# Routing marks in fp32 from VectorE and ScalarE, an expert table by a matmul, and weights loaded first

## The chip, the cores and the metric

The kernel runs on one core of a Trainium2 chip. A core has TensorE (PE, with weight loads shown apart as PEld), VectorE (DVE), ScalarE (ACT), GpSimd (POOL), SyncE (SP), and 16 DMA engines. The metric is device time in microseconds. The kernel before takes 1092.7 us, the median of three runs (1089.59 to 1093.67).

## The reference

Two layers work on `x`, 16 batches of 128 tokens of 256 numbers. Each adds a gated cross-attention and then a gated mixture of experts. The change touches only how the experts' tokens are sorted. Cut to that, with T = 2048 tokens:

```python
def _L0_ffn_ref(x, router_w, gate_w, up_w, down_w):       # E=16 experts, K=2 per token, F=96
    probs = softmax(x @ router_w)
    routing_weights, routing_idx = jax.lax.top_k(probs, K)
    routing_weights = routing_weights / jnp.sum(routing_weights, axis=-1, keepdims=True)
    h = silu(x @ gate_w[e]) * (x @ up_w[e])               # for each expert e
    return sum over the K chosen e of weight * (h @ down_w[e])

def _L1_ffn_ref(...):                                     # E=16, K=4, F=256, with biases
    logits = x @ router_weight.T + router_bias
    top_val, top_idx = jax.lax.top_k(logits, TOP_K)
    top_val = softmax(top_val)
    ...                                                   # gate and up clipped, gate * sigmoid(1.702 * gate)
    return sum over the K chosen e of score * (((up + 1) * glu) @ down_proj[e] + down_proj_bias[e])

x = x + tanh(g_xattn[0]) * attention0(layernorm(x), ctx);  x = x + tanh(g_ffn[0]) * _L0_ffn_ref(layernorm(x), ...)
x = x + tanh(g_xattn[1]) * attention1(layernorm(x), ctx);  x = x + tanh(g_ffn[1]) * _L1_ffn_ref(layernorm(x), ...)
```

## The kernel before

The program is six stages, one after the other: attention, routing and expert tiles of layer 0, then the same of layer 1. A stage is a block in which each engine runs its own list of instructions in the order in which it is written, with semaphores between the engines; a barrier stands between stages. [...]

A route (`route`, L1335) sorts the pairs of a token and a chosen expert by expert, each expert's rows padded to whole tiles of 128 rows: NT = 48 tiles in layer 0 (K = 2) and 80 in layer 1 (K = 4). The tile loop (`run_tiles`, L1570) then gathers the rows of a tile from DRAM, multiplies them with their expert's weights and scatters the results. It can't start before the route has ended.

A route does this, for NB = 16 blocks of 128 tokens:
- The rows are normalized (L115 on DVE), written to DRAM (L1389 on SP), and SP then starts the load of the experts' weights `wup` and `wdown` (L1390, L1391). SP runs its list in order, so these stand behind its wait for `xn`.
- Router loop: per block PE transposes `xn` (L1437), ACT copies the transpose out of PSUM (L1419), and PE multiplies it with the router matrix (L1453). Ahead of that product stands `stay_awake(1)`, a 512-column matmul whose result nobody reads (L1442).
- DVE takes the top K, the weights, and with PE's counts the first row of each expert (L1525, L1526), and from these `slot`, the row of each pair, split into `in_tile` and `in_row` (L1536 to L1539).
- Marks: per block and choice k, DVE writes two bf16 0/1 tables, `is_row` (128 columns, L1544) and `is_tile` (NT columns, L1545). ACT writes a copy of `is_tile` times the token's number in its block (L1425), POOL one times the number of the block and choice (L1410). PE contracts `is_row` with both copies into `psI` (L1471): for each row of each tile, which token and which block belong there. The marks have a ring of 8//K blocks, and DVE waits for PE before it writes over one.
- Expert table: DVE compares all tile numbers with all experts' ends on one partition and adds up (L1549, L1551, L1552).
- Tail: twelve short DVE instructions make from the two sums `target`, the row to scatter to, and `source`, the row to gather (L1555 to L1566).

## Time and profile before

| what | value |
|---|---|
| median of three runs | 1092.7 us (1089.59 to 1093.67) |
| profiled execution | 1096.41 us |
| its span | 1094.7 us |
| mean granted TensorE clock, share of full | 0.873 |
| PE, DVE busy | 781.3 us (71%), 752.2 us (69%) |
| ACT, POOL busy | 559.4 us (51%), 481.7 us (44%) |
| route of layer 0, of layer 1 | about 302 to 353 us, 741 to 811 us |

The span is what the profiler saw from the first to the last instruction of one execution; the execution's own time is a little longer. All times in the rows below count from the start of that span. In rows of instructions, "x" behind a group is how many instructions it holds, and the part in brackets is the idle time ahead of it and what ended it. The shares of busy time are means over six stages with different limits; a route takes 5 to 6 percent of the span each.

### The profile page before, as it was taken

To read this page: it belongs to the slowest core of one execution; us is meant where nothing else is said; L and a number is where in the kernel's file an instruction comes from. 1 tells how busy PE (TensorE), PEld (TensorE's weight loads), DVE (VectorE), ACT (ScalarE), POOL (GpSimd) and SP (SyncE) were. 2 spreads that over 40 slices of the span, in tenths; PEclk is the share of its full clock that TensorE was granted. 3 is DMA by queue.
4 is the path that set the end of the run, shared out by engine and by line. 5 is a ranking of instruction groups with operands and counts; after the bars stand their busy time and mean duration, and the time that the engine had idled before them with its cause. 6 is when DMAs were issued, how large, how long until landed. Compare 5 with 4: busy or idle time off the path is not lost. (4 is left out here: it accounts for less than half of the span.)

```text
span 1094.7 us, 20943 instructions
## 1 busy us (share of the span) xinstructions
PE 781.3 (71%) x6206; PEld 522.2 (48%) x6207; DVE 752.2 (69%) x2444; ACT 559.4 (51%) x1471; POOL 481.7 (44%) x591
## 2 busy tenths in 40 slices
PE   2698888888862866730578887756339999999950
PEld 1233333333251655520235454435228999999940
DVE  7988888887169212257747777735977888888868
ACT  2046666667522433334368888842126565566522
POOL 5634444430022777753203232212245666667634
PEclk9769999999785899985779999978559999999985
DMA  7857777651043333352000000004922222222339
GB/s 247 180 113 158 136 144 132 131 118 18 1 165 87 96 103 102 102 156 85 7 16 23 16 17 15 2 1 155 419 72 68 89 88 91 91 86 91 90 121 306
DMA packets 107032, 113.26 MB, mean 103 GB/s; under 512 B 10704, under 2 KB 97632, under 8 KB 106208
## 3 DMA queue, kind: packets, MB, share of 16 engines
q1 hardware_dynamic: 91056, 76.46, 26.0%
q0 software_dynamic: 12288, 33.57, 10.0%
q10 hardware_dynamic: 3616, 2.36, 0.9%
q8 instruction: 34, 0.56, 0.2%
q14 instruction: 38, 0.31, 0.1%
HBM read 76.12 MB, written 36.24 MB: 103 GB/s over the span
## 5 line engine op out<-in xcount | busy, mean ns | idle before, releaser
L495 ACT ACTIVATE a_E<-a_psB 128x512 f32<-128x512 f32 x256 | 145.6, 597 | 87.7 <-PE a_psB L685 76.0
L550 DVE TENSOR_REDUCE a_nm<-a_psA 128x2 f32<-128x512 f32 x256 | 165.7, 686 | 30.1 <-PE a_psA L655 29.1
L1884 PE MATMUL L_t_psG<-L_t_xT,L_t_wtile 128*128 128x128 f32 x1280 | 159.4, 278 | 1.7 <-ACT L_t_xT L1674 1.7
L1884 PEld LDWEIGHTS L_t_psG<-L_t_xT,L_t_wtile 128*128 128x128 f32 x1280 | 153.9, 193 | 12.6 <-issue 10.6
L1644 POOL DMA_INDIRECT L_results<-L_t_y,L_target x128 | 127.2, 994 | 72.3 <-DVE L_t_y L1813 51.5
L1638 POOL DMA_INDIRECT L_t_x<-L_normed,L_source x128 | 124.4, 972 | 58.0 <-PE L_t_psX L1872 27.8
L685 PE MATMUL a_psB<-a_qstk,a_kstk 60*128 60x256 bf16 x512 | 95.1, 284 | 19.1 <-ACT a_E L495 17.1
L655 PE MATMUL a_psA<-a_kstk,a_qstk 60*128 60x256 bf16 x512 | 99.7, 294 | 3.4 <-DMA a_kstk<-a_stack 2.3
L961 ACT ACTIVATE a_E<-a_S,a_nmax 128x128 f32<-128x128 f32 x256 | 98.7, 391 | 0.0
L1701 ACT ACTIVATE L_t_wtile<-L_wup 128x1024 f32 x80 | 83.5, 1045 | 22.0 <-issue 12.7
L701 PE MATMUL a_psND<-a_E,a_vpad 128*32 128x256 f32 x1024 | 85.9, 410 | 9.8 <-issue 9.2
L903 POOL TENSOR_TENSOR a_kexp<-a_kT,a_quarter 128x512 f32<-128x512 f32 x32 | 32.6, 1040 | 132.0 <-DVE a_kT L1048 132.0
L1907 PE MATMUL L_t_psY<-L_wdown,L_t_h 128*128 x320 | 82.6, 381 | 1.6 <-DVE L_t_y L1813 1.1
L1786 DVE TENSOR_TENSOR L_t_biased<-L_t_psG,L_up_bias 128x512 f32<-128x512 f32 x80 | 55.3, 691 | 33.3 <-PE L_t_psG L1884 32.5
L685 PEld LDWEIGHTS a_psB<-a_qstk,a_kstk 60*128 60x128 bf16 x512 | 31.2, 96 | 93.9 <-ACT a_E L495 60.0
L1778 DVE TENSOR_TENSOR L_t_glu<-L_t_psG,L_t_sig 128x96 f32<-128x96 f32 x48 | 12.4, 258 | 89.0 <-ACT L_t_sig L1686 89.0
L1674 ACT ACTIVATE L_t_xT<-L_t_psX 128x256 f32<-128x256 f32 x128 | 48.6, 380 | 43.8 <-PE L_t_psX L1872 43.4
L1066 DVE CUSTOM_DVE_ANT_0 a_S<-a_psS,a_maskb 128x128 f32<-128x128 f32 x256 | 56.5, 286 | 20.3 <-PE a_psS L1192 20.2
L1872 PE MATMUL L_t_psX<-ident,L_t_x 128*128 128x128 f32 x256 | 51.3, 283 | 18.1 <-DMA L_t_x<-L_normed,L_source 18.0
L1686 ACT ACTIVATE L_t_sig<-L_t_gate 128x256 f32<-128x256 f32 x80 | 33.4, 417 | 58.3 <-DVE L_t_gate L1790 58.3
L1907 PEld LDWEIGHTS L_t_psY<-L_wdown,L_t_h 128*128 128x128 f32 x320 | 54.5, 190 | 6.7 <-issue 2.6
L421 POOL TENSOR_TENSOR a_nmparts<-a_nm,a_zeros 128x32 bf16<-128x32 f32 x16 | 4.0, 251 | 120.6 <-DVE a_nm L550 120.4
(247 smaller groups left out, 1697.2 us busy)
## 6 DMA issues: line engine op xcount, KB each, us to landing
L_t_rows<-L_results SPq DMA_DIRECT2D x24, 512.0 KB, 4.8
a_stack<-a_hi SPq DMA_DIRECT2D x32, 192.0 KB, 2.6
a_qstk<-a_stack SPq DMA_DIRECT2D x32, 192.0 KB
a_kstk<-a_stack SPq DMA_DIRECT2D x32, 192.0 KB
a_stack<-a_mid SPq DMA_DIRECT2D x32, 128.0 KB, 2.6
L_normed<-L_r_xn SPq DMA_DIRECT2D x2, 2048.0 KB, 8.5
L_wdown<-in_L_down SPq DMA_DIRECT2D x1, 4096.0 KB, 35.0
L_wup<-in_L_up SPq DMA_DIRECT2D x1, 3072.0 KB, 17.2
```

The source lines that it names most:

```text
L495: nc.scalar.activation(E[:, c % 8], psB[c % 2][:], ACT.Exp, scale=SCALE0).then_inc(b_exp, 1)
L550: nc.vector.tensor_reduce(nm[:, v, tt, 4 * k + e:4 * k + e + 3:2], score_bank(b, c)[:], AX.X, ALU.max, negate=True).then_inc(a_max, 1)
L655: done = nc.tensor.matmul(score_bank(b, c)[:, x, :], qstk[r, b.u, p, tt * P:tt * P + P], kstk[r, b.u, p, :], start=True, stop=True)
L685: done = nc.tensor.matmul(psB[c % 2][:, st, :], kstk[r, b.u, h // 2, st * P:st * P + P], qstk[r, b.u, h // 2, :], start=True, stop=True)
L701: last = nc.tensor.matmul(psND[32 * i:32 * i + 32, q // 2, :], vpad[:, b.u, st, head(4 * q + i), :], E[:, (4 * q + i) % 8, st, :], start=( ...
L961: last = nc.scalar.activation(E[:, v, h, :], S[:, v, h, :], ACT.Exp, bias=nmax[:, v, h:h + 1], scale=-1.0, accum_out=den[:, v, h:h + 1])
L1066: last = nc.vector.tensor_tensor_reduce(out=S[:, v, h, :], in0=psS[c % 2][:, h % 4, :], in1=maskb[:, b.u, :], scale=-1.0, scalar=BIGGEST, ...
L1638: nc.gpsimd.indirect_dma_start(x[:, n % XB, :], None, cfg.normed, bass.IndirectOffsetOnAxis(ap=cfg.source[:, n:n + 1], axis=0))\
L1644: nc.gpsimd.indirect_dma_start(cfg.results, bass.IndirectOffsetOnAxis(ap=cfg.target[:, n:n + 1], axis=0), y[:, n % XB, :], None).then_inc( ...
L1701: nc.scalar.activation(wtile[:, b.u % 2], cfg.wup[:, bass.ds(e, 1)].rearrange("p o k f -> p (o k) f"), ACT.Copy)\
L1884: last = nc.tensor.matmul(psG[b.u][:, f * P:f * P + P], wtile[:, b.u % 2, k, f * P:f * P + P], xT[:, b.u % 2, k, :], start=(k == 0), stop= ...
L1907: last = nc.tensor.matmul(psY[v][:], hidden, cfg.wdown[:, bass.ds(e, 1), k, :], start=(k == 0), stop=(k == HT - 1))
```

## The change

- `is_row` and `is_tile` are fp32. `is_tile` holds the token's number over all choices instead of 0 or 1, so one sum tells block, choice and token. PE makes one fp32 matmul of NT columns per block and choice, where it made one bf16 matmul of 2 NT columns.
- DVE still makes `is_row` for all blocks, and makes `is_tile` for the even blocks in one instruction with two per-partition scalars (equal to `in_tile`, times `number`). ACT makes it for the odd blocks in two: |tile number - `in_tile`|, then relu(`number` - `number` times that). POOL has no part in the marks. The ring has four blocks in both layers.
- The expert table: DVE takes each expert's end from a diagonal, compares it with the tile numbers in [16, NT], and PE adds over the 16 experts with one matmul.
- The tail has four DVE instructions, as `source` is the low bits of the sum.
- SP starts the loads of `wup` and `wdown` behind that of the router matrix, ahead of the wait for `xn`.
- `stay_awake(1)` in the router loop stands in even blocks only.

The diff, with declarations of semaphores and unchanged context left out:

```diff
...
-        tile_no, past = m.sb("tile_no", [1, NT]), m.sb("past", [1, NT, NE])
-        tile_sum = m.sb("tile_sum", [1, NT])
+        tile_no, past = m.sb("tile_no", [NE, NT], BF16), m.sb("past", [NE, NT], BF16)
+        last_of, ends = m.sb("last_of", [NE, 1]), m.sb("ends", [NE, NE])
-        row_no, number, pad_no = m.sb("row_no", [P, P], BF16), m.sb("number", [P, 1]), m.sb("pad_no", [P, NT])
-        tile_nos = m.sb("tile_nos", [P, NT], BF16)
-        MB = 8 // K
-        is_row = m.sb("is_row", [P, MB, K, P], BF16)
-
-        is_tile = m.sb("is_tile", [P, MB, 3, K, NT], BF16)
-        block_nos = m.sb("block_nos", [P, NB, K])
-        token, block_no, choice, padding = (m.sb(n, [P, NT]) for n in ("token", "block_no", "choice", "padding"))
+        row_no, pad_no, tile_nos = m.sb("row_no", [P, P]), m.sb("pad_no", [P, NT]), m.sb("tile_nos", [P, NT])
+        MB = 4
+        is_row = m.sb("is_row", [P, MB, K, P])
+        is_tile = m.sb("is_tile", [P, MB, K, NT])
+        apart = m.sb("apart", [P, 2, K, NT])
+        number, minus_number = m.sb("number", [P, NB, K]), m.sb("minus_number", [P, NB, K])
+        padding, row_of = m.sb("padding", [P, NT]), m.sb("row_of", [P, NT], U32)
-        psI = m.psum("psI", [P, 2, NT])
+        psI = m.psum("psI", [P, NT])
...
             sp.dma_start(router[:], a[cfg.name + "router"]).then_inc(router_loaded, 16)
             if cfg.biased:
                 sp.dma_start(router_bias[:], a[cfg.name + "router_bias"].partition_broadcast(P)).then_inc(router_loaded, 16)
+            sp.dma_start(cfg.wup[:], a[cfg.name + "up"]).then_inc(cfg.weights_loaded, 16)
+            sp.dma_start(cfg.wdown[:], a[cfg.name + "down"]).then_inc(cfg.weights_loaded, 16)
             sp.wait_ge(s_xn, NB)
             sp.dma_start(cfg.normed.rearrange("(b p) d -> p b d", p=P), xn[:]).then_inc(normed_written, 16)
-            sp.dma_start(cfg.wup[:], a[cfg.name + "up"]).then_inc(cfg.weights_loaded, 16)
-            sp.dma_start(cfg.wdown[:], a[cfg.name + "down"]).then_inc(cfg.weights_loaded, 16)
...
             for dst, pattern, base, step in ((row_no, [[1, P]], 1, 0), (tile_nos, [[1, NT]], 0, 0), (tile_no, [[1, NT]], 0, 0),
-                                             (block_nos, [[P, NB], [NB * P, K]], 0, 0),
-                                             (number, [[1, 1]], 1, 1), (pad_no, [[P, NT]], K * TOKENS + 1, 1)):
+                                             (number, [[P, NB], [TOKENS, K]], 1, 1),
+                                             (minus_number, [[-P, NB], [-TOKENS, K]], -1, -1), (pad_no, [[P, NT]], K * TOKENS + 1, 1)):
                 last = nc.gpsimd.iota(dst[:], pattern=pattern, base=base, channel_multiplier=step,
                                       allow_small_or_imprecise_dtypes=True)
             last.then_inc(numbered, 1)
-            pool.wait_ge(numbered, 1)
-            for b in range(NB):
-                pool.wait_ge(marked, b + 1)
-                nc.gpsimd.tensor_tensor(is_tile[:, b % MB, 2], is_tile[:, b % MB, 0],
-                                        block_nos[:, b, :].unsqueeze(2).broadcast_to([P, K, NT]), ALU.mult).then_inc(blocks_marked, 1)
+            def mark(b):
+                if b >= MB:
+                    act.wait_ge(marks_used, b - MB + 1)
+                for k in range(K):
+                    last = nc.scalar.activation(apart[:, b // 2 % 2, k, :], tile_nos[:], ACT.Abs, bias=in_tile[:, b, k:k + 1], scale=-1.0)
+                last.then_inc(tile_compared, 1)
+                act.wait_ge(tile_compared, b // 2 + 1)
+                for k in range(K):
+                    last = nc.scalar.activation(is_tile[:, b % MB, k, :], apart[:, b // 2 % 2, k, :], ACT.Relu,
+                                                bias=number[:, b, k:k + 1], scale=minus_number[:, b, k:k + 1])
+                last.then_inc(marked_too, 1)
+
             for b in range(NB):
...
             act.wait_ge(shifted_ready, 1)
             nc.scalar.activation(ex[:], shifted[:], ACT.Exp).then_inc(ex_ready, 1)
-            act.wait_ge(numbered, 1)
-            for b in range(NB):
-                act.wait_ge(marked, b + 1)
-                nc.scalar.activation(is_tile[:, b % MB, 1], is_tile[:, b % MB, 0], ACT.Copy, scale=number[:, 0:1])\
-                    .then_inc(tokens_marked, 1)
+            act.wait_ge(placed, 1)
+            for b in range(1, NB, 2):
+                mark(b)
...
                 if b + 1 < NB:
                     transpose(b + 1)
                 pe.wait_ge(xT_ready, b + 1)
-                stay_awake(1)
+                if b % 2 == 0:
+                    stay_awake(1)
                 for k in range(KT):
                     last = nc.tensor.matmul(psL[:, b, :], xT[:, b % 2, k, :], router[:, k, :], start=(k == 0), stop=(k == KT - 1))
                 last.then_inc(scored, 1)
...
             for b in range(NB):
                 last = nc.tensor.matmul(psC[:], keep.ones_bf[:], chosen_bf[:, b, :], start=(b == 0), stop=(b == NB - 1))
             last.then_inc(counted, 1)
+            pe.wait_ge(table_ready, 1)
+            nc.tensor.matmul(psT[0][0:1].rearrange("p k t -> p (k t)")[:, 0:NT], keep.ones_bf[0:NE, 0:1], past[:],
+                             start=True, stop=True).then_inc(table_counted, 1)
             for b in range(NB):
-                pe.wait_ge(tokens_marked, b + 1)
-                pe.wait_ge(blocks_marked, b + 1)
+                pe.wait_ge(marked, b + 1)
+                if b % 2:
+                    pe.wait_ge(marked_too, b // 2 + 1)
                 for k in range(K):
-                    last = nc.tensor.matmul(psI[:], is_row[:, b % MB, k, :], is_tile[:, b % MB, 1:3, k, :], start=(b == 0 and k == 0),
+                    last = nc.tensor.matmul(psI[:], is_row[:, b % MB, k, :], is_tile[:, b % MB, k, :], start=(b == 0 and k == 0),
                                             stop=(b == NB - 1 and k == K - 1))
                 last.then_inc(marks_used, 1)
...
             step(nc.vector.tensor_tensor(first_row[:], src, tiles_of[:], ALU.subtract))
             step(nc.vector.tensor_scalar(first_row[:], first_row[:], float(P), 1.0, ALU.mult, ALU.add))
+            step(nc.vector.tensor_tensor(ends[:], src[0:NE, :], keep.ident[0:NE, 0:NE], ALU.mult))
+            step(nc.vector.tensor_reduce(last_of[:], ends[:], AX.X, ALU.add))
+            dve.wait_ge(numbered, 1)
+            nc.vector.tensor_scalar(past[:], tile_no[:], last_of[:], None, ALU.is_ge).then_inc(table_ready, 1)
+
             dve.wait_ge(ranked, 1)
             step(nc.vector.tensor_tensor(slot[:], psR[:], first_row[:].unsqueeze(1).broadcast_to([P, NB, NE]), ALU.add))
             step(nc.vector.tensor_tensor(slot[:], slot[:], chosen[:], ALU.mult))
...
                 last = nc.vector.max(top_slot[:, b, :], slot[:, b, :])
             step(last)
-            dve.wait_ge(numbered, 1)
             step(nc.vector.tensor_scalar(in_tile[:], top_slot[:], 1.0 / P, -0.5 - 0.5 / P, ALU.mult, ALU.add))
             step(nc.vector.tensor_scalar(in_tile[:], in_tile[:], ROUND, None, ALU.add))
             step(nc.vector.tensor_scalar(in_tile[:], in_tile[:], ROUND, None, ALU.subtract))
-            step(nc.vector.scalar_tensor_tensor(in_row[:], in_tile[:], -float(P), top_slot[:], ALU.mult, ALU.add))
+            made[0] += 1
+            nc.vector.scalar_tensor_tensor(in_row[:], in_tile[:], -float(P), top_slot[:], ALU.mult, ALU.add)\
+                .then_inc(router_step, 1)
+            dve.sem_inc(placed, 1)
+            dve.wait_ge(router_step, made[0])
             for b in range(NB):
                 if b >= MB:
                     dve.wait_ge(marks_used, b - MB + 1)
                 for k in range(K):
-                    nc.vector.tensor_scalar(is_row[:, b % MB, k, :], row_no[:], in_row[:, b, k:k + 1], None, ALU.is_equal)
-                    last = nc.vector.tensor_scalar(is_tile[:, b % MB, 0, k, :], tile_nos[:], in_tile[:, b, k:k + 1], None,
-                                                   ALU.is_equal)
+                    last = nc.vector.tensor_scalar(is_row[:, b % MB, k, :], row_no[:], in_row[:, b, k:k + 1], None, ALU.is_equal)
+                    if b % 2 == 0:
+                        last = nc.vector.tensor_scalar(is_tile[:, b % MB, k, :], tile_nos[:], in_tile[:, b, k:k + 1],
+                                                       number[:, b, k:k + 1], ALU.is_equal, ALU.mult)
                 last.then_inc(marked, 1)
-            step(nc.vector.tensor_tensor(past[:], tile_no[:].unsqueeze(2).broadcast_to([1, NT, NE]),
-                                         src[0:1, :].unsqueeze(1).broadcast_to([1, NT, NE]), ALU.is_ge))
-            step(nc.vector.tensor_reduce(tile_sum[:], past[:], AX.X, ALU.add))
-            nc.vector.tensor_scalar(cfg.tile_expert[:], tile_sum[:], NE - 1.0, None, ALU.min)
+            dve.wait_ge(table_counted, 1)
+            nc.vector.tensor_scalar(cfg.tile_expert[:], psT[0][0:1].rearrange("p k t -> p (k t)")[:, 0:NT], NE - 1.0, None, ALU.min)
             dve.wait_ge(marks_used, NB)
-            nc.vector.tensor_scalar(padding[:], psI[:, 0, :], 0.0, None, ALU.is_equal)
-            nc.vector.tensor_copy(token[:], psI[:, 0, :])
-            step(nc.vector.tensor_copy(block_no[:], psI[:, 1, :]))
-            step(nc.vector.tensor_tensor(padding[:], padding[:], pad_no[:], ALU.mult))
...
-            nc.vector.tensor_scalar(cfg.source[:], token[:], 1.0, 0.0, ALU.subtract, ALU.max).then_inc(done, 1)
-            dve.wait_ge(done, 1)
+            nc.vector.tensor_scalar(row_of[:], psI[:], 1.0, 1.0, ALU.max, ALU.subtract)
+            step(nc.vector.scalar_tensor_tensor(padding[:], psI[:], 0.0, pad_no[:], ALU.is_equal, ALU.mult))
+            nc.vector.tensor_scalar(cfg.source[:], row_of[:], TOKENS - 1, None, ALU.bitwise_and)
+            step(nc.vector.scalar_tensor_tensor(cfg.target[:], psI[:], 1.0, padding[:], ALU.subtract, ALU.add))
```

PE, in the router loop of layer 0, before: `psW` is the target of the wake matmul, `psL` holds the logits, `psT` the transposes.
```order
L1442 MATMUL L_r_psW<-ones_bf,ident_bf 128x512 [waits L0_r_xT_ready]
L1453 MATMUL L_r_psL<-L_r_router,L_r_xT 128x16 x2
L1437 MATMUL L_r_psT<-ident,L_r_xn 128x128 [waits L0_r_xT_ready,L0_r_xn]
L1437 MATMUL L_r_psT<-ident,L_r_xn 128x128
L1442 MATMUL L_r_psW<-ones_bf,ident_bf 128x512 [waits L0_r_xT_ready]
L1453 MATMUL L_r_psL<-L_r_router,L_r_xT 128x16 x2
L1437 MATMUL L_r_psT<-ident,L_r_xn 128x128 [waits L0_r_xT_ready,L0_r_xn]
L1437 MATMUL L_r_psT<-ident,L_r_xn 128x128
```

And now:
```order
L1446 MATMUL L_r_psW<-ones_bf,ident_bf 128x512 [waits L0_r_xT_ready]
L1458 MATMUL L_r_psL<-L_r_router,L_r_xT 128x16 x2
L1441 MATMUL L_r_psT<-ident,L_r_xn 128x128 [waits L0_r_xT_ready,L0_r_xn]
L1441 MATMUL L_r_psT<-ident,L_r_xn 128x128
L1458 MATMUL L_r_psL<-L_r_router,L_r_xT 128x16 [waits L0_r_xT_ready]
L1458 MATMUL L_r_psL<-L_r_router,L_r_xT 128x16
L1441 MATMUL L_r_psT<-ident,L_r_xn 128x128 [waits L0_r_xT_ready,L0_r_xn]
L1441 MATMUL L_r_psT<-ident,L_r_xn 128x128
```

The wake matmul of every second block is gone; there the product of the logits itself waits for ACT's copy `xT`.

ACT, in layer 0 from the exponentials of the router's softmax on, before: `xT` is the copy of a transpose, `ex` the exponentials, and then come the 16 multiplied marks.
```order
L1419 ACTIVATE L_r_xT<-L_r_psT 128x256 [waits L0_r_scored,L0_r_x_T] x14
L1421 ACTIVATE L_r_ex<-L_r_shifted 128x256 [waits L0_r_shifted_ready]
L1425 ACTIVATE L_r_is_tile<-L_r_is_tile,L_r_number 128x96 [waits L0_r_marked,L0_r_numbered]
L1425 ACTIVATE L_r_is_tile<-L_r_is_tile,L_r_number 128x96 [waits L0_r_marked] x15
L1339 UNCONDITIONAL_BRANCH
```

And now, down to the third of the eight blocks that ACT marks:
```order
L1427 ACTIVATE L_r_ex<-L_r_shifted 128x256 [waits L0_r_shifted_ready]
L1413 ACTIVATE L_r_apart<-L_r_tile_nos,L_r_in_tile 128x48 [waits L0_r_placed]
L1413 ACTIVATE L_r_apart<-L_r_tile_nos,L_r_in_tile 128x48
L1417 ACTIVATE L_r_is_tile<-L_r_apart,L_r_number,L_r_minus_number 128x48 [waits L0_r_tile_compared]
L1417 ACTIVATE L_r_is_tile<-L_r_apart,L_r_number,L_r_minus_number 128x48
L1413 ACTIVATE L_r_apart<-L_r_tile_nos,L_r_in_tile 128x48 x2
L1417 ACTIVATE L_r_is_tile<-L_r_apart,L_r_number,L_r_minus_number 128x48 [waits L0_r_tile_compared]
L1417 ACTIVATE L_r_is_tile<-L_r_apart,L_r_number,L_r_minus_number 128x48
L1413 ACTIVATE L_r_apart<-L_r_tile_nos,L_r_in_tile 128x48 [waits L0_r_marks_used]
```

ACT waits no longer for DVE's `marked` but for `placed` (`in_tile` is there), then makes its own marks; the second kind of instruction waits for the first, and from the third of its blocks on for PE's `marks_used`.

SP, in the route of layer 0, before:
```order
L1383 UNCONDITIONAL_BRANCH [waits barrier_Pool_Activation_PE_DVE_SP_release]
L1385 DMA L_r_router<-in_L_router 128x32
L1389 DMA L_normed<-L_r_xn 128x16x256 [waits L0_r_xn]
L1390 DMA L_wup<-in_L_up 128x6144
L1391 DMA L_wdown<-in_L_down 96x4096
L1339 UNCONDITIONAL_BRANCH [waits L0_r_normed_written]
```

And now:
```order
L1382 UNCONDITIONAL_BRANCH [waits barrier_Pool_Activation_PE_DVE_SP_release]
L1384 DMA L_r_router<-in_L_router 128x32
L1387 DMA L_wup<-in_L_up 128x6144
L1388 DMA L_wdown<-in_L_down 96x4096
L1390 DMA L_normed<-L_r_xn 128x16x256 [waits L0_r_xn]
L1339 UNCONDITIONAL_BRANCH [waits L0_r_normed_written]
```

The two weight transfers stand ahead of the wait for `xn` instead of behind it, and the write of the normalized rows behind them.

## Rows read from the trace of the kernel before

**Rows 1.** the chain of waits, in order of time: start us, us, what
```profile
810.90 0.81 issue
```

**Rows 2.** busy by stretch: us, busy time (instructions) of each engine, clock, DMA
```profile
309.30:323.20 13.90, 13.59 (x113) 12.68 (x111) 6.07 (x24) 6.04 (x16) 3.34 (x8) 1.00 0.55 176
336.44:350.08 13.64, 5.09 (x32) 2.19 (x32) 13.61 (x66) 5.98 (x16) 6.21 (x16) 0.50 0.02 4
776.58:807.49 30.91, 11.05 (x64) 6.40 (x64) 30.82 (x130) 8.98 (x16) 12.71 (x16) 0.50 0.64 273
```

**Rows 3.** instructions in order of time, POOL and DVE, layer 1's marks
```profile
790.56 0.72 POOL L1410 TENSOR_TENSOR L_r_is_tile<-L_r_is_tile,L_r_block_nos 128x320 bf16<-128x320 bf16 x1 [1.06 <-DVE L_r_is_tile L1545]
790.57 0.75 DVE L1545 TENSOR_SCALAR L_r_is_tile<-L_r_tile_nos,L_r_in_tile 128x80 bf16<-128x80 bf16 x1
...
791.40 0.23 DVE L1545 TENSOR_SCALAR L_r_is_tile<-L_r_tile_nos,L_r_in_tile 128x80 bf16<-128x80 bf16 x1
```

**Rows 4.** the same, layer 1: last contraction, last instruction of the tail
```profile
806.80 0.69 PE L1471 MATMUL L_r_psI<-L_r_is_tile,L_r_is_row 128*128 128x160 bf16 x4 [2.26 <-POOL L_r_is_tile L1410]
...
810.21 0.20 DVE L1566 TENSOR_SCALAR L_source<-L_r_token 128x80 uint32<-128x80 f32 x1
```

**Rows 5.** the same, PEld and PE, one block of layer 0's router loop
```profile
321.66 0.10 PEld L1442 LDWEIGHTS L_r_psW<-ones_bf,ident_bf 128*128 128x128 bf16 x1
...
321.77 0.38 PE L1442 MATMUL L_r_psW<-ones_bf,ident_bf 128*128 128x512 bf16 x1
...
321.98 0.29 PE L1453 MATMUL L_r_psL<-L_r_router,L_r_xT 128*128 128x16 f32 x2
```

**Rows 6.** ACT: three groups by form (busy, mean ns, idle), one pair
```profile
L961 ACT ACTIVATE a_E<-a_S,a_nmax 128x128 f32<-128x128 f32 x256 | 98.7, 391 | 0.0
...
L931 ACT ACTIVATE a_xn<-x,a_shift,a_rstd 128x256 f32<-128x256 f32 x16 | 8.0, 588 | 7.8 <-DVE a_shift L1012 7.8
...
L1701 ACT ACTIVATE L_t_wtile<-L_wup 128x1024 f32 x80 | 83.5, 1045 | 22.0 <-issue 12.7 <-PEq L1339 6.3 <-PE L_t_psG L1884 3.0
...
811.59 2.00 ACT L1701 ACTIVATE L_t_wtile<-L_wup 128x1024 f32 x2 [6.31 <-PEq L1339]
```

**Rows 7.** instructions in order of time: DVE in fp32, tile loop and norm
```profile
476.73 0.34 DVE L1848 TENSOR_SCALAR w<-w,L_t_wrs 128x256 f32<-128x256 f32 x1
477.00 0.28 DVE L1849 TENSOR_SCALAR L_t_diag<-ident,L_t_ws 128x128 f32<-128x128 f32 x1
477.19 0.34 DVE L1848 TENSOR_SCALAR w<-w,L_t_wrs 128x256 f32<-128x256 f32 x1
...
751.65 2.83 DVE L115 TENSOR_SCALAR L_r_xn<-x,L_r_mv,L_r_rstd 128x256 f32<-128x256 f32 x8
```

**Rows 8.** the same, PE, first two tiles of layer 1's tile loop
```profile
816.77 3.51 PE L1884 MATMUL L_t_psG<-L_t_xT,L_t_wtile 128*128 128x128 f32 x16
...
820.34 1.95 PE L1884 MATMUL L_t_psG<-L_t_xT,L_t_wtile 128*128 128x128 f32 x16
```

**Rows 9.** busy by stretch, the same two tiles
```profile
816.60:820.00 3.40, 3.40 (x18) 3.40 (x17) 0.00 (x0) 0.38 (x1) 2.15 (x3) 0.50 0.29 92
820.00:823.40 3.40, 3.40 (x32) 3.40 (x32) 1.37 (x3) 2.96 (x5) 1.56 (x2) 0.99 0.28 77
```

**Rows 10.** SP's queue by time; DMA issues: KB each, us to landing
```profile
742.01 0.33 SPq L1387 DMA_DIRECT2D L_r_router_bias<-in_L_router_bias  x1
...
L_wdown<-in_L_down SPq DMA_DIRECT2D x1, 4096.0 KB, 35.0
...
L_normed<-L_r_xn SPq DMA_DIRECT2D x2, 2048.0 KB, 8.5
```

**Rows 11.** busy by stretch, end of layer 1's attention
```profile
727.90:731.30 3.40, 3.14 (x16) 2.86 (x16) 0.78 (x3) 1.58 (x3) 0.01 (x1) 0.50 0.00 0
731.30:734.70 3.40, 2.17 (x40) 1.35 (x38) 0.50 (x2) 1.20 (x2) 1.45 (x2) 1.00 0.02 5
```

**Rows 12.** groups of PE by line, 727.90 to 731.30: busy, mean ns, idle
```profile
L1201 PE MATMUL a_psE<-ident,a_E 128*128 128x128 f32 x12 | 2.9, 416 | 0.0
```

More of the change, by code:

```diff
@@ L1375, in route @@
         chosen_ready, shifted_ready, ex_ready, ranked, counted = m.sems("chosen_ready shifted_ready ex_ready ranked counted")
-        numbered, normed_written, marked, tokens_marked, blocks_marked, marks_used, done = m.sems(
-            "numbered normed_written marked tokens_marked blocks_marked marks_used done")
+        numbered, normed_written, placed, tile_compared, marked, marked_too, marks_used, table_ready, table_counted = m.sems(
+            "numbered normed_written placed tile_compared marked marked_too marks_used table_ready table_counted")
         if cfg.biased:
@@ L1554, in _ @@
             dve.wait_ge(marks_used, NB)
-            nc.vector.tensor_scalar(padding[:], psI[:, 0, :], 0.0, None, ALU.is_equal)
-            nc.vector.tensor_copy(token[:], psI[:, 0, :])
-            step(nc.vector.tensor_copy(block_no[:], psI[:, 1, :]))
-            step(nc.vector.tensor_tensor(padding[:], padding[:], pad_no[:], ALU.mult))
-            step(nc.vector.tensor_tensor(token[:], token[:], block_no[:], ALU.add))
-            step(nc.vector.tensor_tensor(padding[:], padding[:], token[:], ALU.add))
@@ L1561, in _ @@
-            nc.vector.tensor_scalar(cfg.target[:], padding[:], 1.0, None, ALU.subtract)
-            step(nc.vector.tensor_scalar(choice[:], block_no[:], 1.0 / TOKENS, 0.5 / NB - 0.5, ALU.mult, ALU.add))
-            step(nc.vector.tensor_scalar(choice[:], choice[:], ROUND, None, ALU.add))
-            step(nc.vector.tensor_scalar(choice[:], choice[:], ROUND, None, ALU.subtract))
-            step(nc.vector.scalar_tensor_tensor(token[:], choice[:], -float(TOKENS), token[:], ALU.mult, ALU.add))
```

## The prediction

> **What bounds the kernel now.** I read the chain of waits first. In order of time its longest pieces begin at 810.90 [rows 1], with the gather of layer 1's first row tile, so its shares by line say nothing of routing; what lies ahead of 810.90 is routing, and no tile starts before it ends. The same holds in layer 0. So each microsecond by which a route ends earlier moves all that follows, and the change must be read from three stretches of each route: the loop over router logits, the marks, and the tail that turns the sums into `source` and `target`.
>
> The busy times by stretch show what limits each [rows 2]. In layer 0's router loop (309.30 to 323.20, 0.87 us per block) PE is busy 13.59 of 13.90 us at the full clock: PE bounds it. In both mark stretches, from the first mark to the last contraction, DVE is busy all but 0.1 us (13.61 of 13.64 and 30.82 of 30.91), PE a third, at the low clock: DVE bounds them. The order of instructions there shows why DVE is slow [rows 3]: a comparison of 80 columns takes 0.75 us when POOL's multiplication runs beside it and 0.23 otherwise, once in each block. The two hold each other up. The tail is twelve short DVE instructions between PE's end at 807.49 and 810.41 [rows 4], 2.92 us, 0.243 each.
>
> **The router loop.** PE loses eight 512-column wake matmuls per route. The load of its weights, 0.10 us, is the lower price; the upper is 0.21 from its start to the next matmul's (321.77 to 321.98) [rows 5]. Loads and matmuls overlap in this loop, so I take the middle, 0.16, times 8: 1.3 us per route, 2.6 in all, bounds 1.6 and 3.4. ACT's copy, which PE waits for, is 6.04 us of 13.90 [rows 2] and hides under what is left.
>
> **The expert table.** Two waited DVE steps and one comparison now stand before `slot`; at 0.243 for each of two [rows 4] and half of it for the third, which nothing behind it waits for, 0.6 us per route, -1.2 in all. The two wide instructions that go ran behind the last marks while PE still waited for POOL, and I give nothing for them. The one small matmul stands on PE ahead of the marks' first, when PE is idle; `tile_expert` waits for it long after it is done. 0.
>
> **The marks.** DVE now makes `is_row` for all blocks and `is_tile` for even ones, ACT `is_tile` for odd ones, POOL nothing. Prices for layer 1 (K=4, 80 columns):
> - ACT: three rows [rows 6], 391 ns for 128 columns with one pointer, 588 for 256 with two, 1045 for 1024 with none, are met by 194 + 91 per pointer + 0.831 per column. Abs has one pointer: 0.351 us. Relu has two: 0.442. Two instructions in a row overlap by 0.09 (two of 1.045 took 2.00). The wait between Abs and Relu loses that overlap and, as an estimate, 0.04 more: 0.13. An odd block is 4 x 0.26 + 0.13 + 4 x 0.35 = 2.57.
> - DVE: fp32 with one pointer has a pitch of 0.19 at 128 columns (477.00 to 477.19) and 0.27 at 256 (476.73 to 477.00), 0.6 ns per column; with two pointers and 256 columns it is 2.83/8 = 0.35 [rows 7]. For 80 columns 0.35 - 176 x 0.0006 = 0.25. A pair of blocks is 8 x 0.19 + 4 x 0.25 = 2.54.
> - PE: one fp32 matmul is two passes, 8 per block. Sixteen passes took 3.51 us at 816.77 and 1.95 at 820.34 [rows 8], 0.22 and 0.12; the clock was 0.50 of full (1.2 GHz) in the first stretch and 0.99 (2.4 GHz) in the second [rows 9]. These passes had 128 columns, mine have 80, so both are upper prices: 1.76 per block low, and some 0.9 full.
>
> ACT and DVE run beside each other, so a pair costs 2.57 and eight cost 20.6. With the last block's PE work the stretch is 21.6 us at the full clock. At the low one PE is the bound: 16 x 1.76 = 28.2, ahead of it 1.8 until DVE has made block 0 (4 x 0.19 + 4 x 0.25), and 0.3 for the last step: 30.3. PE starts low, is then busy without a gap, and in [rows 9] a PE busy without a gap got the full clock within 3.4 us; I take 0.8 for the start: 22.4 against 30.91, gain 8.5 (bounds 0.6 and 9.3).
>
> The Trainium skill, page "ScalarE: Activation LUTs", section "Rules for kernel authors", says to do relu-like work on VectorE, and to budget about 0.3 us per ACTIVATE plus 0.83 ns per element. The slope agrees with the rows' 0.831. By that budget, an estimate, an odd block would be 8 x 0.37 = 2.93 instead of 2.57, and the sum 2.9 us smaller. The rows tell pointers and overlap apart, and on VectorE alone the block pair would be 8 x 0.19 + 8 x 0.25 = 3.5; so I go by the rows.
>
> Layer 0 (K=2, 48 columns): by the same formulas ACT's pair is 2 x 0.235 + 0.13 + 2 x 0.325 = 1.25, DVE's 4 x 0.19 + 2 x 0.23 = 1.22, so eight pairs are 10.0 and the stretch 10.8 at the full clock. At the low one PE needs 16 x 4 x 0.22 = 14.1, and with 0.8 for block 0 and 0.2 at the end the stretch is 15.1. Its columns are few and I don't know whether the clock rises; middle 13.0 against 13.64, gain 0.6 (bounds -1.5 and 2.8).
>
> **The tail.** Four instructions at 0.243 are 0.97 instead of 2.92: 1.95 in layer 1. Layer 0 loses as many, of 48 columns, nearly as long: 1.9.
>
> **Weights first.** SP's weight transfers move ahead of its wait for the normalized rows, next to 742.01; the write of these rows is then queued behind them. From issue to landing the last weights took 35.0 us and the write 8.5 [rows 10]: 742.3 + 35.0 + 8.5 = 786, against a route that would end near 798. The gather needs both then, so I price it at 0 on both sides. The cover is 12 us; without it the gather would start later by what is missing. That the transfers run beside the router loop costs nothing so far: in layer 0 they do already, at a DMA share of 0.55 [rows 2].
>
> **Sum.** 2.6 - 1.2 + 0.6 + 8.5 + 1.95 + 1.9 = 14.35 us. The profiled execution took 1096.41 (span 1094.7), 3.7 above the median of 1092.7. 1096.4 - 14.35 = 1082.1, less 3.7: **1078**. With every upper bound (2.2 more in layer 0, 0.8 each in layer 1 and in the wakes) 18.2 us, 1074.
>
> **Rivals.**
> A, the forecast: 1078, own range 1074 to 1084. Chance 0.65.
>
> B: PE stays at the low clock through both marks, and becomes the bound in DVE's place. For it: the clock is 0.50 in both mark stretches now, though PE has work every block [rows 2]. Against it: PE now has two fp32 passes where it had one of bf16, with no gaps. The sum loses 2.1 (layer 0 at -1.5) and 7.9 (layer 1 at 0.6): 4.35, 1088. Chance 0.09.
>
> D: DVE's fp32 comparisons cost twice the 0.6 ns per column of the multiplications in [rows 7], since no row shows an fp32 comparison with pointers. `is_row` would be 0.27, `is_tile` 0.30, layer 1's pair 3.3, 0.75 x 8 = 6 more; layer 0's pair 1.6, some 1 more. 7.35 us, 1085. Against it: both are the same kind of instruction with a pointer, and the bf16 comparison of 80 columns, 0.23 us long [rows 3], lies close to the multiplication of 128, 0.28. Chance 0.18.
>
> C, slower: with half the wake matmuls the router loop loses the full clock. What is left on PE is transposes and 16-column matmuls. A block of 0.79 (0.87 - 1.3/16) would cost 1.8 times that (3.51/1.95 [rows 8]), 0.63 more; in 28 of 32 blocks 17.7 us; the marks, which then also stay low, lose the 10.0 of B. 14.35 - 27.7 = -13.3: 1106. Without the marks' part it decides from 14.35/0.63 = 23 blocks, with it from 4.35/0.63 = 7. Against it: at 727.90 PE was at 0.50 with 12 transposes by one line among 16 matmuls, and at 731.30 the clock was full [rows 11, 12]: transposes raised it. Chance 0.08.
> The Trainium skill, "TensorE: Matmul & The Clock Gate", section "Part 4: PE-mode transpose", says the full clock does not engage for transposes, as they don't count as busy in the same way. By that rule C would be the likelier end. The stretch at 727.90 disagrees, as far as these transposes are of that mode, so the chance stays small.
>
> **How the numbers follow.** A measurement of this kernel can tell about 0.5% (5.5 us) from no change: 1087.2 to 1098.2 is "same". A and D lie on the faster side but for some of their slow tail; B lies in "same"; C lies in "slower" in all but its mild cases. Faster 0.84, same 0.09, slower 0.07. The range holds A with its fast bound and a little below for cheaper passes, D and B with a margin: 1072 to 1090; C is left out.
>
> **What would show it.** Router loop: 0.79 us per block at clock 1.00. Marks of layer 1: 22 to 23 us, clock 0.50 only at the start, ACT and DVE both busy over 90%; of layer 0: 11 to 15. No 0.75 us comparison left. Tail near 1.0. Last weight landing before the gather's first issue, POOL idle in the marks. A clock of 0.50 through the marks is B, with a gap on DVE; a DVE pitch of 0.26 and more with ACT waiting is D; 0.50 in the router loop is C. It is also wrong if PE's passes cost over 0.3 us for a reason other than the clock, or if ACT waits for free buffers: a ring of four blocks holds two pairs, and block b needs PE to be done with block b-4.

## The result, and where the time went

Over 20 runs each, the changed kernel takes 1088.77 us (median; 1081.01 to 1103.46), the one before 1091.52 (1087.82 to 1103.48). The ratio is 0.9945, 95% interval 0.9918 to 0.9972: 6.0 us faster, somewhere between 3 and 9. The prediction said 14.35. (Ratios are taken over undisturbed runs of both; a few of the highest, of a slower state, are left out of them.)

The profiled execution took 1088.70 us, 7.7 less than the one of before. The two routes account for 6.0 of it. The rest lies where nothing was changed: -1.4 ahead of the first router loop, -1.3 between the routes, +1.0 behind the second. In the runs below these stretches differ as much and more (the first loop starts at 303.9 to 318.7), while a stretch of the route that is left alone comes out alike within 0.35. So experiments are read by stretches, and their whole times only as a check. Cut at the first transpose of the loop, DVE's first step on the logits, the first mark, the last contraction and the last DVE instruction, in us:

| stretch | before, layers 0, 1 | changed | forecast of the difference | measured |
|---|---|---|---|---|
| router loop | 13.92, 13.92 | 12.49, 12.50 | -2.6 | -2.85 |
| logits to first mark | 13.25, 13.21 | 13.77, 13.98 | +1.2 | +1.29 |
| marks | 13.64, 30.91 | 14.86, 29.45 | -9.1 | -0.24 |
| tail | 2.81, 2.92 | 0.69, 0.81 | -3.85 | -4.23 |
| sum | | | -14.35 | -6.03 |

All that is missing is missing in the marks. The same windows of the changed kernel that answer to [rows 2] (us; busy time and instructions of PE, PEld, DVE, ACT, POOL; clock; DMA share; GB/s):

```profile
307.86:320.35 12.49, 12.20 (x105) 10.99 (x103) 6.07 (x23) 6.04 (x16) 3.49 (x8) 1.00 0.99 303
334.12:348.98 14.86, 13.89 (x64) 13.73 (x64) 10.50 (x49) 10.06 (x32) 0.00 (x0) 0.50 0.01 2
771.43:800.88 29.45, 27.59 (x128) 27.38 (x128) 20.52 (x97) 20.48 (x64) 0.00 (x0) 0.50 0.32 124
```

Read the second and third from left to right: PE and its weight loads fill the stretch, DVE and ACT are busy for 70% of it, POOL is idle, and the clock is 0.50 throughout. DVE was the bound before; PE is now. The chain of instructions on PE and the tail say the same:

```profile
773.28 27.59 PE L1480 MATMUL L_r_psI<-L_r_is_tile,L_r_is_row 128*128 128x80 f32 x128 [4.87 <-DVE L_r_is_tile L1563]
...
800.92 0.24 DVE L1571 TENSOR_SCALAR L_r_row_of<-L_r_psI 128x80 uint32<-128x80 f32 x1 [5.81 <-PE L_r_psI L1480]
...
801.46 0.23 DVE L1574 SCALAR_TENSOR_TENSOR L_target<-L_r_psI,L_r_padding 128x80 uint32<-128x80 f32 x1
```

128 passes without a gap, 0.2155 us each (in layer 0 13.89/64 = 0.217 with 48 columns), and DVE waits 5.81 us for the last. What feeds PE came out as priced, groups of ACT by form (busy, mean ns, idle before):

```profile
L1417 ACT ACTIVATE L_r_is_tile<-L_r_apart,L_r_number,L_r_minus_number 128x80 f32<-128x80 f32 x32 | 11.9, 443 | 0.3
L1413 ACT ACTIVATE L_r_apart<-L_r_tile_nos,L_r_in_tile 128x80 f32<-128x80 f32 x32 | 8.9, 350 | 12.4 <-DVEq L1555 7.9 <-PE L_r_psI L1480 4.6
```

The prediction's fit to [rows 6] gave 442 and 351. But ACT waits for PE, 4.6 us, where it should have been the other way round.

### The profile page after: what moved, and what is told of

Same layout as the page of the kernel before. It is cut to its first block and busy times, and to the rows that moved or that the text cites. A ratio compares the mean times of both kernels' runs of the same rounds, so it can differ in the third digit from the quotient of the medians.

```text
span 1087.0 us, 21057 instructions
## 1 busy us (share of the span) xinstructions
PE 802.3 (74%) x6288; PEld 550.2 (51%) x6289; DVE 736.4 (68%) x2382; ACT 575.3 (53%) x1535; POOL 463.1 (43%) x559
## 5 line engine op out<-in xcount | busy, mean ns | idle before, releaser
L1891 PEld LDWEIGHTS L_t_psG<-L_t_xT,L_t_wtile 128*128 128x128 f32 x1280 | 154.1, 194 | 14.1 <-issue 12.0
L1708 ACT ACTIVATE L_t_wtile<-L_wup 128x1024 f32 x80 | 83.5, 1045 | 23.3 <-issue 14.1
L1914 PE MATMUL L_t_psY<-L_wdown,L_t_hT 96*128 x96 | 32.9, 424 | 30.2 <-ACT L_t_hT L1698 28.8
```

What stands on the lines that cost most here:

```text
L1708: nc.scalar.activation(wtile[:, b.u % 2], cfg.wup[:, bass.ds(e, 1)].rearrange("p o k f -> p (o k) f"), ACT.Copy)\
L1891: last = nc.tensor.matmul(psG[b.u][:, f * P:f * P + P], wtile[:, b.u % 2, k, f * P:f * P + P], xT[:, b.u % 2, k, :], start=(k == 0), stop= ...
L1914: last = nc.tensor.matmul(psY[v][:], hidden, cfg.wdown[:, bass.ds(e, 1), k, :], start=(k == 0), stop=(k == HT - 1))
```

## Experiments

The theory after the trace: the low clock alone made the marks long, and PE being busy without a gap does not raise it here. The rival: a pass of 80 or 48 columns is held up by loading 128 columns of fp32 weights, whatever the clock. All edits are on the changed kernel unless said otherwise. The kernel before was run again beside them, in three groups, with medians of 1094.96, 1095.04 and 1091.12 us; the ratios below are to these, and a kernel that ran once has none. Each stretch is read from one profiled execution. Marks in us, layers 0 and 1:

| kernel | marks | median time, us (runs) |
|---|---|---|
| changed | 14.86, 29.45 | 1088.77 (20) |
| wakes in the marks | 19.50, 25.58 | 1086.89 (10) |
| wakes in the gap ahead | 13.65, 28.53 | 1095.93 (1) |
| tables exchanged | 11.41, 22.09 | 1079.86 (4) |
| padded to 128 columns | 12.36, 22.23 | 1077.52 (1) |
| all marks on DVE | 14.87, 29.48 | 1085.89 (1) |
| exchanged, all marks on DVE | 13.93, 28.60 | 1085.05 (1) |
| old marks | 13.00, 29.75 | 1083.05 (1) |
| exchanged, no wakes in the loop | 11.66, 22.30 | 1080.59 (6) |
| exchanged, weights late | 11.31, 22.10 | 1086.19 (1) |
| padded, wakes in the gap, none in the loop | 10.63, 21.36 | 1076.93 (6) |

**Wake matmuls within the marks.**

```diff
                 if b % 2:
                     pe.wait_ge(marked_too, b // 2 + 1)
+                stay_awake(1)
```

> The changed kernel with one 512-column wake matmul ahead of each block's contraction in the marks. Theory 1 (the low clock alone made the marks long): the granted clock in the marks rises to 1.00 after some microseconds, a pass then takes 0.11 to 0.12 us, ACT and DVE become the bound with 2.57 per pair, and the marks take 22 to 24 us in layer 1 (29.4 in the changed kernel) and 11 to 13 in layer 0 (14.9): about 9 us less in all, near 1080. Theory 2 (a pass of 80 columns is held up by the load of its 128 columns of fp32 weights, 0.21 us at any clock): the clock may rise, but a pass stays at 0.21, and with 16 x 0.21 for the wakes the marks take some 31 and 17 us: 5 us slower than the changed kernel.

Measured: ratio to before 0.9912 (95% interval 0.9859 to 0.9965). Three windows, the first in layer 0's marks, the others in layer 1's:

```profile
344.20:347.60 3.40, 3.40 (x17) 3.13 (x16) 1.88 (x8) 2.23 (x8) 0.00 (x0) 0.50 0.01 2
...
785.20:788.60 3.40, 3.40 (x18) 3.22 (x17) 2.16 (x11) 2.61 (x8) 0.00 (x0) 0.54 0.02 10
788.60:792.00 3.40, 3.40 (x31) 3.32 (x31) 3.27 (x17) 3.01 (x10) 0.00 (x0) 1.00 0.00 0
```

In layer 1 the clock rose after some 13 us, and 31 matmuls, wakes among them, then fit where 18 did before: the passes follow the clock, so a price that holds at any clock falls. In layer 0 it never rose, though PE was busy 3.40 of 3.40, and the wakes only cost time (19.50). Both layers missed the expected 11 to 13 and 22 to 24: the wakes were not a safe way to the clock.

**Wakes in the gap ahead of the marks.**

```diff
+            stay_awake(24)
             pe.wait_ge(table_ready, 1)
```

> The changed kernel with 24 wake matmuls in the gap on PE ahead of the marks, none within them. Theory 1a (only the start was missing: PE comes to the marks at the low clock, but would hold the full one): clock 1.00 throughout, marks 21 to 23 us in layer 1, 11 to 12 in layer 0. Theory 1b (the marks' own passes don't hold the full clock either): the marks begin at 0.11 per pass, the clock falls to 0.50 within them, and they end at 26 to 29 us in layer 1 and 13 to 14.5 in layer 0. Theory 2 (weight loads): 0.21 per pass from the first one, 29 and 15.

Theory 1b. In both layers PE came to the marks at the full clock and lost it there: in layer 0 the clock fell 2.7 us after the first pass, with PE busy all that time, in layer 1 1.2 us after it (first pass and windows of layer 0, then windows of layer 1):

```profile
345.90 3.50 PE L1481 MATMUL L_r_psI<-L_r_is_tile,L_r_is_row 128*128 128x48 f32 x21 [0.39 <-DVE L_r_is_tile L1564]
...
345.20:348.60 3.40, 2.77 (x21) 2.29 (x20) 3.40 (x19) 3.30 (x13) 0.00 (x0) 1.00 0.00 0
348.60:352.00 3.40, 3.40 (x19) 3.40 (x18) 3.40 (x18) 2.58 (x9) 0.00 (x0) 0.50 0.00 0
...
778.80:782.20 3.40, 1.69 (x14) 1.36 (x13) 3.37 (x17) 3.37 (x12) 0.00 (x0) 0.99 1.07 378
782.20:785.60 3.40, 3.40 (x17) 3.34 (x17) 3.40 (x18) 3.33 (x11) 0.00 (x0) 0.50 1.15 451
```

So the cold start was not the cause: these passes did not hold the clock either. In layer 1, PE had waited 1.71 us for the first block just before; but the last version below waits 1.78 and 1.30 us there, ahead of wider passes, and keeps the clock. From start to start a pass took 0.112 us before the fall and 0.213 behind it, with 48 columns and with 80. The two routes are 2.2 us shorter than in the changed kernel; the whole time of this run is longer because its first loop starts at 318.7 instead of 307.9.

**The two tables exchanged on PE.**

```diff
...
-                    last = nc.tensor.matmul(psI[:], is_row[:, b % MB, k, :], is_tile[:, b % MB, k, :], start=(b == 0 and k == 0),
+                    last = nc.tensor.matmul(psI[0:NT, :], is_tile[:, b % MB, k, :], is_row[:, b % MB, k, :], start=(b == 0 and k == 0),
...
+            pe.wait_ge(rows_copied, 1)
+            nc.tensor.transpose(psT[1][:, 0, 0:NT], turned[0:NT, :], keep.ident[0:NT, 0:NT]).then_inc(rows_turned, 1)
...
```

> The changed kernel with the two tables of the contraction exchanged on PE: is_tile (80 or 48 columns) is loaded as weights, is_row (128 columns) streams through, and one transpose at the end turns the result. As many passes, as much made by DVE and ACT, 0.7 us more in each tail. Theory 1 with what PE streams as the cause of the low clock (80 and 48 columns per pass against 128): the clock rises within some us as it did in the first two expert tiles of layer 1, whose passes have 128 columns; marks of 22 to 23.5 us in layer 1, 11 to 12.5 in layer 0; 7 us faster than the changed kernel. If PE's busy share alone counts: the clock stays at 0.50, a pass at 0.21, marks 28 to 29.5 and 14 to 15. Theory 2 (weight loads are the price): at 0.50 a pass falls with the columns loaded, to 0.13 in layer 1 and 0.08 in layer 0, and the marks are bound by DVE and ACT at 0.50 of the clock.

Measured: ratio to before 0.986 (0.9772 to 0.9948), the two routes 9.8 us shorter than in the changed kernel. Layer 1's marks, windows, then PE:

```profile
769.40:772.80 3.40, 3.40 (x18) 3.40 (x17) 3.40 (x18) 2.68 (x9) 0.00 (x0) 0.50 1.10 422
772.80:776.20 3.40, 3.40 (x32) 3.40 (x31) 3.40 (x17) 3.33 (x12) 0.00 (x0) 0.96 0.81 338
776.20:779.60 3.40, 2.75 (x23) 2.26 (x21) 3.40 (x18) 3.37 (x11) 0.00 (x0) 1.00 0.03 14
```
```profile
779.88 1.98 PE L1482 MATMUL L_r_psI<-L_r_is_row,L_r_is_tile 128*80 128x128 f32 x16 [0.51 <-ACT L_r_is_tile L1419]
782.41 1.95 PE L1482 MATMUL L_r_psI<-L_r_is_row,L_r_is_tile 128*80 128x128 f32 x16 [0.55 <-ACT L_r_is_tile L1419]
```

The clock rises as it did in [rows 9], PE is idle 0.5 us per pair and waits for ACT, and a pair takes 2.53 us, where the prediction said 2.57. This is the marks stretch that was forecast: 22.09 against 22.4. At 0.50, 18 passes fill 3.40 us with 80 columns loaded, as with 128 in the padded kernel below. The second form of the weight-load rival gave 0.13 per pass, 26 in 3.40, so it falls too.

**Padded to 128 columns.** The exchange changes what is loaded and what is streamed. Padding changes only what is streamed.

```diff
...
-        is_tile = m.sb("is_tile", [P, MB, K, NT])
+        is_tile = m.sb("is_tile", [P, MB, K, P])
...
+            nc.gpsimd.memset(is_tile[:], 0.0)
...
```

> The changed kernel with is_tile padded by zeros to 128 columns in both layers: the same weights are loaded (is_row, 128 columns of fp32), as many passes, but each streams 128 columns instead of 80 or 48. Theory S (what PE streams decides whether it gets the full clock): as after the exchange of the tables the clock rises within the first 4 to 7 us, marks 22 to 23 us in layer 1 (29.4 in the changed kernel, 22.1 with the exchange) and 11 to 12.5 in layer 0 (14.9; 11.4). Rival W (the exchange helped because it loads narrower weights): the clock stays at 0.50, a pass at 0.215, marks 28 to 30 and 14 to 15.

Theory S. Two windows of layer 0's marks and two of layer 1's:

```profile
336.40:339.80 3.40, 3.40 (x20) 3.40 (x19) 2.71 (x13) 2.60 (x10) 0.00 (x0) 0.56 0.00 0
339.80:343.20 3.40, 3.18 (x27) 2.86 (x25) 3.40 (x18) 3.30 (x13) 0.00 (x0) 1.00 0.02 7
...
769.60:773.00 3.40, 3.40 (x18) 3.40 (x18) 3.40 (x18) 2.60 (x9) 0.00 (x0) 0.51 1.13 429
773.00:776.40 3.40, 3.40 (x33) 3.40 (x33) 3.40 (x18) 3.33 (x11) 0.00 (x0) 1.00 0.73 304
```

At 0.50 the padded pass costs what the narrow one did, 18 in 3.40 us (the changed kernel from 780.00 to 783.40); on PE the streamed columns were the only difference, and with them the clock rose in both layers, 6.1 and 4.6 us after the first pass. The added columns hold only zeros. At the full clock, too, a padded pass takes 0.112 us from start to start, as a narrow one did with wakes in the gap.

**All marks on DVE**, on the changed kernel and on the exchanged one.

```diff
...
-            for b in range(1, NB, 2):
-                mark(b)
...
-                    if b % 2 == 0:
+                    if True:
...
```

> The changed kernel with all marks made by DVE, none by ACT. If PE bounds the marks (theories 1 and 2 both): DVE's 16 x (4 x 0.19 + 4 x 0.25) = 28 us stand just beside PE's 27.6, so layer 1's marks take 29 to 31 us (29.4 now), and layer 0's, 16 x 0.84 = 13.4 beside PE's 13.9, 14.5 to 15.5 (14.9 now): within 2 us of the changed kernel. If ACT's half was what the stage waits for, the marks would get shorter; if DVE's were, longer by 8 us.

> The kernel with the two tables exchanged, and with all marks made by DVE. Beside it stands the same edit on the changed kernel, where the marks of layer 1 took 29 us either way as PE bounded them. With PE at the full clock DVE is the bound: 16 x 1.76 = 28.2, so layer 1's marks take 28.5 to 29.5 us against 22.1 with ACT's half, and layer 0's 16 x 0.84 = 13.4 to 14 against 11.4. If ACT's half is worth nothing with PE out of the way either: 22 and 11.

Layer 1's marks, first of the changed kernel without ACT's half:

```profile
769.70:799.18 29.48, 27.63 (x128) 27.42 (x128) 27.57 (x129) 0.00 (x0) 0.00 (x0) 0.50 0.33 126
```

and of the exchanged one without it:

```profile
769.05:797.65 28.60, 19.45 (x128) 16.11 (x128) 27.54 (x129) 0.00 (x0) 0.00 (x0) 0.88 0.34 131
```

DVE's work is the same 27.5 us in both. The first is a second look at the narrow passes: again 0.50 throughout. With PE as the bound ACT's half was worth nothing (29.48 against 29.45); with PE out of the way, 6.5 us (28.60 against 22.09) and 2.5 in layer 0.

**The old marks in the changed kernel.** bf16 tables with POOL's and ACT's multiplications (L1544, L1545, L1425 and L1410 of before) and a ring of 8//K, all else as changed.

> The changed kernel with the marks of before (bf16, POOL and ACT multiply, ring of 8//K), all else as changed; the tail has three instructions more than the changed kernel's four, as there are again two sums. If the rewritten marks were worth almost nothing, as the trace of the changed kernel says: marks again 13.6 us in layer 0 and 30.9 in layer 1 (14.9 and 29.4 changed), the router loop at 12.5, the tail at 1.5, and the two routes together 4.3 us shorter than before, 1.7 longer than in the changed kernel. If instead the parts do not add up (the weights' earlier transfer or the table slows the marks), the marks differ from 13.6 and 30.9 by over 0.5.

Tail 1.28 and 1.47, as expected; the marks are 0.64 and 1.16 shorter than before, which was not. The last POOL multiplication tells why. In layer 1 before, beside the table's instruction on DVE:

```profile
804.60 1.47 DVE L1549 TENSOR_TENSOR L_r_past<-L_r_tile_no,L_r_sums 1x1280 f32<-1x1280 f32 x1
...
804.76 1.89 POOL L1410 TENSOR_TENSOR L_r_is_tile<-L_r_is_tile,L_r_block_nos 128x320 bf16<-128x320 bf16 x1 [1.06 <-DVE L_r_is_tile L1545]
```

and here, with the table made earlier:

```profile
793.33 0.72 POOL L1410 TENSOR_TENSOR L_r_is_tile<-L_r_is_tile,L_r_block_nos 128x320 bf16<-128x320 bf16 x1 [1.06 <-DVE L_r_is_tile L1557]
```

1.89 - 0.72 = 1.17 us, on the path (in layer 0 0.99 - 0.35 = 0.64). So moving the table gave 1.8 us in the marks of both routes, and the new marks alone cost 14.86 - 13.00 in layer 0 and gave 29.75 - 29.45 in layer 1: 1.6 us slower in all than the old.

**No wakes in the router loop**, on the exchanged kernel.

```diff
-                if b % 2 == 0:
-                    stay_awake(1)
```

> The kernel with the two tables exchanged, and with no wake matmul in the router loop at all (the changed kernel has 8 per route, the one before 16; the 14 ahead of the loop stay). Theory S with transposes counted as work like any other: the loop keeps the clock at 1.00 and gets shorter by what the first eight gave, 1.4 us, 12.5 to 11.1 in each route: 2.9 us less than with the exchange alone. The rival C of the prediction: without them the clock falls to 0.50 within the loop, and a block costs 1.3 to 1.5 us: the loop takes 17 to 21 us, and the kernel is 10 to 17 us slower than with the exchange alone.

Ratio to before 0.9895 (0.985 to 0.994), not told apart from the exchange alone. The loop of either route:

```profile
303.93:315.55 11.62, 11.33 (x97) 10.25 (x95) 5.42 (x21) 6.02 (x16) 2.98 (x8) 1.00 0.99 297
734.68:746.31 11.63, 11.33 (x97) 10.29 (x95) 4.93 (x20) 6.03 (x16) 2.73 (x8) 1.00 0.94 402
```

Behind the 14 wakes ahead of the loop the clock stays at 1.00 on transposes and 16-column products alone: rival C falls. The second eight wakes were worth 0.88 us (0.11 each, near the lower price of 0.10 in [rows 5]), the first eight 1.43 (0.18 each): the expected 1.4 was a miss.

**Weights late**, on the exchanged kernel: the two transfers back behind the write of the normalized rows.

> The kernel with the two tables exchanged, and the weights' transfers back behind the write of the normalized rows. The prediction's price for their place was 0: the weights, 42 us in transfer from the write's issue, would then end near 786, before the route's end near 790, so route and first tile keep their times within 0.3 us (route of layer 1 from loop to tail 49.8 us, gather 0.8 us behind it). If the earlier place has a worth with the shorter route: the first product of layer 1's tile loop waits for the weights, and comes over 1 us later behind the route's end than with the exchange alone. If the transfers beside the marks slow them: marks over 22.4 us.

The first transposes of the tile loop come 4.85 us after the route's end, 4.98 in the exchanged kernel, and the first product 6.60 and 6.66. The last load behind the weights, `down_bias`, which the tile loop also waits for, is issued at 758.63 and lands 38.7 us later, at 797.3; the route ends at 798.1:

```profile
758.63 1.76 SPq L1395 DMA_DIRECT2D L_down_bias<-in_L_down_bias  x1
...
L_down_bias<-in_L_down_bias SPq DMA_DIRECT2D x1, 2048.0 KB, 38.7
...
792.00:795.00 3.00, 2.41 (x21) 1.98 (x19) 2.73 (x14) 2.97 (x11) 0.00 (x0) 1.00 1.01 431
795.00:798.00 3.00, 1.36 (x9) 1.01 (x9) 0.90 (x5) 0.43 (x2) 0.00 (x0) 1.00 0.10 44
```

Zero, but with 0.8 us of cover left. In the exchanged kernel this load lands at 778.18, 11.8 us ahead of the route's end. The higher whole time of this run comes from ahead of the routes (its first loop starts at 314.4, the exchanged kernel's at 305.9).

**A version that beats both**: the padding, 24 wakes in the gap, none in the loop.

> The changed kernel with three edits put together: is_tile padded by zeros to 128 columns, 24 wake matmuls in PE's gap ahead of the marks, none in the router loop. If theory S holds also from the first pass on (PE comes to the marks at the full clock, and 128 columns per pass hold it): no pass at 0.22, marks bound by ACT and DVE from the start, 21.4 to 21.9 us in layer 1 (22.2 with the padding alone) and 10.5 to 11.2 in layer 0 (12.4); router loops 11.6 each; together 3.2 us less than with the padding alone, 1074 to 1078. If the clock falls within the marks all the same, since PE now waits for ACT between blocks: marks of 23 us and more, and 12 and more.

Ratio to before 0.9813 (0.9747 to 0.988), 20 us faster than before at the middle of the interval; the two routes are 14.1 us shorter than in the changed kernel. The marks run at the full clock from the first pass (windows of both layers, then PE in layer 1):

```profile
340.20:350.20 10.00, 9.23 (x64) 7.74 (x64) 9.32 (x47) 8.86 (x30) 0.00 (x0) 1.00 0.01 2
770.90:792.30 21.40, 16.41 (x128) 14.89 (x128) 20.13 (x98) 19.03 (x61) 0.00 (x0) 1.00 0.46 176
...
771.97 2.05 PE L1480 MATMUL L_r_psI<-L_r_is_tile,L_r_is_row 128*128 128x128 f32 x16 [1.30 <-DVE L_r_is_tile L1563]
774.46 2.05 PE L1480 MATMUL L_r_psI<-L_r_is_tile,L_r_is_row 128*128 128x128 f32 x16 [0.44 <-DVE L_r_is_tile L1563]
```

The same 24 wakes that were lost on narrow passes now save 1.7 and 0.9 us against the padding alone, as the wider passes keep the clock through the waits. With the shorter loops the routes are 4.4 us shorter than with the padding alone, where 3.2 was expected.

## Why the prediction was wrong

Step by step:
- Router loop: right, -2.85 for -2.6. That the loop would keep its clock was right too.
- Table ahead of `slot`: right, +1.29 for +1.2. "I give nothing for them" about the two wide instructions was wrong: they lengthened POOL's last multiplication, 0.64 and 1.16 us.
- Supply of the marks: right. 2.53 per pair for 2.57 in layer 1, 1.23 for 1.25 in layer 0, once PE was out of the way; ACT's 443 and 350 ns for 442 and 351, and ACT was idle 0.3 us in all between the two kinds, in eight blocks, as the estimated 0.04 each has it. (DVE's 8 x 0.19 + 4 x 0.25 is 2.52, not 2.54; ACT's 2.57 was the larger either way.) The budget in the Trainium skill's page "ScalarE: Activation LUTs", section "Rules for kernel authors", 0.37 us for either kind by my estimate, lies between the two measured, and the pair of blocks came out below the 2.93 of that budget. (The 2.9 us that it was said to take off the sum counts layer 1 alone.)
- PE in the marks: the step that failed. "PE starts low, is then busy without a gap, and in [rows 9] a PE busy without a gap got the full clock within 3.4 us; I take 0.8 for the start." PE was busy without a gap for 27.6 us at 0.50. The passes of [rows 9] streamed 128 columns, the new ones 80 and 48, and padding these to 128 raised the clock. Busy was what I took from these rows; the 128 columns they also had I took for a matter of price only. In layer 1 this cost 7.0 of the 8.5 us, and of the 1.46 gained there 1.16 came from the table. In layer 0 I didn't know and took a middle; that cost 1.8. The prices of a pass held: 0.213 us at 0.50 for 0.22, 0.112 at 1.00 for 0.12.
- Rival B was what happened: its 30.3 and 15.1 us for the marks stand against 29.45 and 14.86, its 1088 against 1088.8. It got a chance of 0.09, because I held "no gaps" against it. That 1088.8 lies in the stated 1072 to 1090 is owed to the margin for B and D, not to the path that was forecast; and 1088 came closer than B's parts, which add up to 4.35 us where the routes gave 6.0.
- Rival C's mechanism fell in the loop: behind 14 wakes, transposes and narrow products held the clock at 1.00 for 11.6 us without another. The Trainium skill, "TensorE: Matmul & The Clock Gate", section "Part 4: PE-mode transpose", says that the full clock doesn't engage for transposes; the loop with no wakes disagrees, as far as its transposes are of that mode. D fell: with all marks on DVE the 64 pairs of `is_row` and `is_tile` took 27.54 us, 0.43 each, where 0.19 + 0.25 was forecast and D had 0.57.
- Tail: right, -4.23 for -3.85. Weights first: right, 0. In the changed kernel the last of the loads landed at 782.95, 18.7 us ahead of the route's end.

## What to carry to other kernels

When a change turns one engine's wait into another's work, price that work at both levels of PE's clock, and take the full one only from rows with the same shape of pass, not from rows that share only "busy". A narrow fp32 pass with 128 columns loaded cost as much here as one of 128 columns (0.213 us at the low clock, 0.112 at the full one), so padding the streamed operand with zeros cost PE nothing and brought the full clock. Half the work moved to an idle engine was worth nothing here until the engine behind it kept up (29.48 us against 29.45, then 28.60 against 22.09).

## What was not expected of the hardware

- PE busy 3.40 of 3.40 us, window after window, at a granted clock of 0.50, for 27.6 us, with fp32 passes of 80 columns; the same passes padded to 128 had 1.00 4.6 us after the first. How the chip weighs what is streamed stays open: the runs tell only these shapes apart.
- One 512-column wake per block did not raise the clock in layer 0 in 19 us, and raised it in layer 1 only after 13.
- With 128 columns loaded, fp32 passes of 48, 80 and 128 streamed columns cost the same: 0.213 us from start to start at the low clock, 0.112 at the full one. No run has passes that are narrow on both sides, so what sets this price stays open.
- Narrow passes also lost a full clock that 24 wakes had won ahead of them, 1.2 and 2.7 us after the first pass; passes of 128 columns kept it.
